# Attention over a window of 160 instead of 192 keys per entry, found in steps of 32 keys

### Which function is being tuned?

```python
def xattn(hidden_q, hidden_kv, attention_mask, position_bias, Wq, Wk, Wv, Wo):
    q = (hidden_q @ Wq).reshape(b, lq, h, dh)
    k = (hidden_kv @ Wk).reshape(b, lk, h, dh)
    v = (hidden_kv @ Wv).reshape(b, lk, h, dh)
    score = jnp.einsum('bqhd,bkhd->bhqk', q, k) * scale + position_bias
    probs = softmax(where(mask, score, -inf))
    ctx = jnp.einsum('bhqk,bkhd->bqhd', where(mask, probs, 0), v)
    return ctx.reshape(b, lq, h * dh) @ Wo

_lenS2 = 1024 - jax.random.randint(..., (2,), 0, 1024 // 4 + 1)   # drawn for each entry
mask = logical_not(arange(1024) < _lenS2)                       # (2, 512, 1024)
x = x + tanh(g_xattn) * xattn(layernorm(x), ctx, mask, bias, Wq, Wk, Wv, Wo)
x = x + tanh(g_ffn) * ffn(layernorm(x), ...)
```

### Which lines change?

The window KW goes from 192 to 160 keys and the grain of the search from 64 to 32. Context, K, the bias and the mask are held in 2 x 160 columns in place of 2 x 192. In V before its transpose and in the probabilities, entry 0 takes columns 0 to 159 and entry 1 columns 224 to 383, with 64 columns of zero between them that are written once; so the transposes, the split of V and the products with V keep their 384 columns. The branch to the tight path asks for a span of at most 160 keys.

```diff
-    KW = 192
+    KW = 160
     TAIL = KW - P
+    KS = P + 2 * TAIL
+    K_AT = (0, 2 * KS - KW)
-    TK = B * KW
+    TC = B * KW
+    TK = B * KS
     TT = TK // P
-    GRAIN = 64
+    GRAIN = 32
...
-            return probs_n[:, t % QT, t // QT * KW:(t // QT + 1) * KW]
+            return probs_n[:, t % QT, K_AT[t // QT]:K_AT[t // QT] + KW]
...
+                V.memset(probs_n[:, :, KW:K_AT[1]], 0.0)
+                V.memset(vT[:, KW:K_AT[1]], 0.0).then_inc(gap_done, 1)
...
-                        mm = project(proj_ps[0], "k", ctxT_n, slice(0, TK), n)
+                        mm = project(proj_ps[0], "k", ctxT_n, slice(0, TC), n)
...
-                        mm = project(turn_ps[0], "v", ctxT_n, slice(0, TK), n)
+                        mm = project(turn_ps[0], "v", ctxT_n, slice(0, TC), n)
...
-                        for b, rows in (((0, slice(0, P)),), ((0, slice(0, TAIL)), (1, slice(TAIL, P))), ((1, slice(0, P)),))[n]:
+                        for b, rows in (((0, slice(0, P)),), ((0, slice(0, KS - P)), (1, slice(KS - P, P))), ((1, slice(0, P)),))[n]:
...
-                    copy(vT[:, 0:TK], turn_ps[0][:, 0:TK]).then_inc(vT_sb, 1)
+                    copy(vT[:, 0:B * K_AT[1]].rearrange("p (b n) -> p b n", b=B)[:, :, 0:KW],
+                         turn_ps[0][:, 0:TC].rearrange("p (b n) -> p b n", n=KW)).then_inc(vT_sb, 1)
```

More of the change, by code:

```diff
@@ L170, in program @@
     hs1_paired = at("hs1_paired", part(X, 0, 16), [P, QT, D])
-    ctxT_n = at("ctxT_n", part(C, 0, 24), [P, 2, NC, TK], F32R)
+    ctxT_n = at("ctxT_n", part(C, 0, 24), [P, 2, NC, TC], F32R)
     hide_n = at("hide_n", part(HIDE, 4, 3), [P, T, KW], BF16)
-    kT_n = at("kT_n", part(KQ_K, 0, 3), [P, 2, TK], F32R)
+    kT_n = at("kT_n", part(KQ_K, 0, 3), [P, 2, TC], F32R)
     v_n = at("v_n", part(VV, 0, 3), [P, 2, TT, DH], F32R)
@@ L198, in program @@
     (STD, R0, V1, V2, V3, RSTD, VAR1, LOGVAR, NORM, SIG, U, GATE, COEF, TOTAL) = range(14)
-    seen = at("seen", place(0.125), [P, B, NG])
-    grain = at("grain", place(0.125), [P, 2, NG])
-    found = at("found", place(0.4375), [P, 112])
+    seen = at("seen", place(0.25), [P, B, NG])
+    grain = at("grain", place(0.25), [P, 2, NG])
+    found = at("found", place(0.8125), [P, 208])
     seen_grain, start_at, end_at = (found[:, n * B * NG:(n + 1) * B * NG] for n in range(3))
@@ L286, in start_dst_n, with start_src_n @@
             t, c = (k % 8) // 2 if k < 8 else (k - 8) // 2 if k < 14 else QT + (k - 14) // 2, 4 * (k % 2)
-            return (ctxT_n if 8 <= k < 14 else xnT_p)[:, :, c:c + 4, t * P:(t + 1) * P]
+            if 8 <= k < 14:
+                return ctxT_n[:, :, c:c + 4, CTX_COLS[t]]
+            return xnT_p[:, :, c:c + 4, t * P:(t + 1) * P]
+        CTX_COLS = (slice(0, P), slice(P, P + 2 * TAIL), slice(TC - P, TC))
+        def start_src_n(k):
+            return START_PAIRED[k % 4].rearrange("p (c n) -> p c n", n=P)[:, :, 0:2 * TAIL if k in (10, 11) else P]
         ACC = [turn_ps[0], turn_ps[1], score_half[0], score_half[1]]
@@ L386, in program @@
         pool_out = sem("pool_out")
+        gap_done = sem("gap_done")
         norm_done = sem("norm_done")
@@ L752, in attend_tight @@
                 load_ctx(1, 0, TAIL, 0, P)
-                load_ctx(1, TAIL, P - TAIL, 1, 0)
-                load_ctx(2, 0, P, 1, P - TAIL)
+                load_ctx(1, TAIL, TAIL, 1, 0)
+                load_ctx(2, 0, P, 1, TAIL)
                 load_y(1)
@@ L1356, in kq @@
                     if part_ == 0:
-                        ins = less(kT_n[:, LO, :], proj_ps[0][:, 0:TK], kT_n[:, HI, :])
+                        ins = less(kT_n[:, LO, :], proj_ps[0][:, 0:TC], kT_n[:, HI, :])
                     else:
@@ L1365, in start_group @@
                     dst = start_dst_n(k)
-                    less(dst[:, LO], START_PAIRED[k % 4].rearrange("p (c n) -> p c n", n=P), dst[:, HI]).then_inc(start_lo, 1)
+                    less(dst[:, LO], start_src_n(k), dst[:, HI]).then_inc(start_lo, 1)
                 def normal(t):
@@ L1390, in share_p @@
                     dve.wait_ge(coef_step, 4 * g + 2 * b + 2)
-                    p_b = probs_n[:, :, b * KW:(b + 1) * KW]
+                    p_b = probs_n[:, :, K_AT[b]:K_AT[b] + KW]
                     V.tensor_tensor(p_b, p_b, recip_p[:, own].unsqueeze(2).to_broadcast((P, QT, KW)), ALU.mult).then_inc(norm_done, 1)
@@ L1809, in _, with turn_blocks @@
         def _(pe):
-            def turn_blocks(dst, blocks):
+            def turn_blocks(dst, blocks, rows=P):
                 for n, blk in enumerate(blocks):
-                    last = pe.transpose(dst[:, n * P:(n + 1) * P], blk, ident[:])
+                    last = pe.transpose(dst[:, n * P:n * P + rows], blk, ident[0:rows, 0:rows])
                 return last
@@ L2191, in start_group @@
                         pe.wait_ge(ctx_load[j], DMA * (2 if j == 1 else 1))
-                        src = stage_p[j // 2][:, j % 2, :]
+                        src = stage_p[j // 2][0:2 * TAIL if j == 1 else P, j % 2, :]
                     else:
@@ L2197, in start_group @@
                     c = 4 * (k % 2)
-                    turn_blocks(START_PAIRED[k % 4], [src[:, (c + n) * P:(c + n + 1) * P] for n in range(4)]).then_inc(start_ps, 1)
+                    turn_blocks(START_PAIRED[k % 4], [src[:, (c + n) * P:(c + n + 1) * P] for n in range(4)],
+                                2 * TAIL if k in (10, 11) else P).then_inc(start_ps, 1)
                 def scores(g, t, first):
@@ L2212, in turn_v @@
                     pe.wait_ge(vT_sb, g + 1)
+                    pe.wait_ge(gap_done, 1)
                     pe.wait_ge(score_sb, T * g + T - 1)
@@ L2891, in kq @@
                     if part_ == 0:
-                        ins = copy(kT_n[:, HI, :], proj_ps[0][:, 0:TK])
+                        ins = copy(kT_n[:, HI, :], proj_ps[0][:, 0:TC])
                     else:
@@ L2898, in start_group @@
                     act.wait_ge(start_ps, k + 1)
-                    copy(start_dst_n(k)[:, HI], START_PAIRED[k % 4].rearrange("p (c n) -> p c n", n=P)).then_inc(start_hi, 1)
+                    copy(start_dst_n(k)[:, HI], start_src_n(k)).then_inc(start_hi, 1)
                 def out_n(g, b):
```

### Where does the old version spend its time?

One profiled execution on the slowest core, in us unless ns is written; L12 is line 12 of the kernel. 1 busy time (PEld: TensorE's weight loads), 2 busy tenths in 40 slices (PEclk: granted clock), 3 DMA queues, 4 the chain that ended last, 5 costly groups with the idle time before them and its releaser, 6 DMA issues.

```text
span 1353.1 us, 19525 instructions
## 1 busy us (share of the span) xinstructions
PE 1291.6 (95%) x6815; PEld 1116.2 (82%) x6815; DVE 718.8 (53%) x1457; ACT 562.5 (42%) x1156; POOL 206.7 (15%) x283
## 2 busy tenths in 40 slices
PE   2799999999999999999999999989999999999985
PEld 2689889889889988988998898868888887788864
DVE  6655555555555555555555555552222375564566
ACT  3354444445444444444444444451112143353433
POOL 0112112112111211211221121100000024003022
PEclk9899999999999999999999999989999999999988
DMA  8253454445345345434534544665555567566623
GB/s 256 68 145 113 118 166 123 115 143 142 107 135 158 113 117 161 128 107 145 148 108 126 163 117 117 211 204 201 200 189 187 174 230 282 183 242 214 236 74 127
DMA packets 195823, 212.94 MB, mean 157 GB/s; under 512 B 14595, under 2 KB 146693, under 8 KB 195589
## 3 DMA queue, kind: packets, MB, share of 16 engines
q1 hardware_dynamic: 195716, 211.61, 49.6%
HBM read 173.82 MB, written 37.75 MB: 156 GB/s over the span
## 4 chain that ended last, share of the span: by engine, by line
PE 93%; DVE 4%; issue 1%; ACT 1%; DMA 1%; DVEq 0%; POOL 0%; SPq 0%
PE proj_ps L2175 25%; PE turn_ps L1826 10%; PE proj_ps L1826 10%; PE turn_ps L2312 10%; PE score_ps L2312 9%; PE score_ps L1817 6%; PE head_ps L2231 4%; PE proj_ps L2312 3%; PE turn_ps L1812 2%; PE out_ps L2231 2%; PE score_ps L1812 2%; PE proj_ps L2354 2%; PE out_ps L2312 2%; PE head_ps L2312 2%; PE proj_ps L2290 1%; PE head_ps L2344 1%
## 5 line engine op out<-in xcount | busy, mean ns | idle before, releaser
L929 POOL TENSOR_TENSOR bias_n<-bias_n,hide_n 128x192 f32<-128x192 f32 x256 | 155.2, 628 | 706.1 <-DMA bias_n<-in_fside_Bx32xSxS_dram 654.3
L1015 DVE TENSOR_TENSOR wo_n<-wo_in,wo_n 128x1024 fp32r<-128x1024 f32 x96 | 126.7, 1321 | 217.8 <-ACT wo_n L2635 217.2
L2635 ACT ACTIVATE wo_n<-wo_in 128x1024 fp32r<-128x1024 f32 x96 | 101.7, 1059 | 253.5 <-PE out_ps L2312 139.6
L2175 PE MATMUL proj_ps<-xnT_p,wq 128*128 128x512 f32 x768 | 181.4, 392 | 1.4 <-DVE xnT_p L1015 1.4
L1826 PE MATMUL turn_ps<-ctxT_n,wv 128*128 128x384 f32 x768 | 182.2, 346 | 0.0
L2175 PE MATMUL proj_ps<-xnT_p,wq_odd 128*128 128x512 f32 x768 | 181.3, 392 | 0.0
L2175 PEld LDWEIGHTS proj_ps<-xnT_p,wq 128*128 128x128 f32 x768 | 143.0, 188 | 31.3 <-DVE xnT_p L1015 1.8
L2175 PEld LDWEIGHTS proj_ps<-xnT_p,wq_odd 128*128 128x128 f32 x768 | 143.0, 188 | 29.6
L1380 DVE CUSTOM_DVE_ANT_0 probs_n<-score_ps,bias_n 128x192 f32<-128x192 f32 x256 | 88.7, 355 | 133.1 <-PE score_ps L1817 65.8
L2911 ACT ACTIVATE probs_n<-probs_n,row 128x192 f32<-128x192 f32 x256 | 116.3, 455 | 99.2 <-DVE row L1380 99.2
L2312 PE MATMUL turn_ps<-wo_n,oT_in 128*128 128x512 f32 x576 | 149.0, 394 | 0.0
(11 more groups left out here) (230 smaller groups left out, 1584.8 us busy)
## 6 DMA issues: line engine op xcount, KB each, us to landing
wo_in<-in_L_xattn_Wo_dram SPq DMA_DIRECT2D x96, 512.0 KB, 3.8
oT_dram<-oT_n SPq DMA_DIRECT2D x64, 512.0 KB, 3.3
bias_n<-in_fside_Bx32xSxS_dram SPq DMA_DIRECT2D x256, 96.0 KB, 2.2
raw<-in_L_xattn_Wk_dram SPq DMA_DIRECT2D x32, 512.0 KB, 4.6
raw<-in_L_xattn_Wq_dram SPq DMA_DIRECT2D x32, 512.0 KB, 5.2
raw_v<-in_L_xattn_Wv_dram SPq DMA_DIRECT2D x32, 512.0 KB, 4.1
oT_in<-oT_dram SPq DMA_DIRECT2D x32, 512.0 KB, 3.9
oT_in<-oT_dram SPq DMA_DIRECT2D x64, 256.0 KB, 2.7
```

The lines of the kernel that those rows point to most:

```text
L929: nc.gpsimd.tensor_tensor(bias_n[:, n, :], bias_n[:, n, :], hide_n[:, n, :], ALU.add).then_inc(bias_masked, 1)
L1015: return V.tensor_tensor(dst, src, hi.bitcast(F32), ALU.subtract)
L2175: return pe.matmul(dst[:, 0:cols.stop - cols.start], weights[:, a, c * DH:(c + 1) * DH], src[:, b, c, cols], start=(n == 0), stop=(n == 3 ...
L2635: return A.activation(dst, src, ACT.Copy, scale=scale)
```

### What were the times without the change?

| | before |
|---|---|
| time, median of 3 runs | 1354.0 us (1353.22 to 1355.87) |
| the profiled execution: its time, its span | 1354.89 us, 1353.1 us |
| granted TensorE clock, mean | 0.983 |
| TensorE matmul / weight load busy | 95% / 82% |
| VectorE, ScalarE, GpSimd busy | 53%, 42%, 15% |
| DMA, mean | 157 GB/s |

### Did it help?

Faster: a run takes 3.3% less time than it did.

The changed kernel took 1309.98 us (median of 4 runs, 1308.26 to 1311.66) against 1354.93 us (4 runs, 1353.22 to 1357.92, the three of the table before and one more) for the kernel before. The ratio is 0.9666, with a 95% interval of 0.9643 to 0.9689: 45 us or 3.3% faster.

What follows compares the result with a forecast made beforehand. TensorE, with 93% of the chain, was taken to bound the kernel. K and V at 36 to 41 us and scores at 9 to 10 summed to 45 to 51 us off: 1305 us, 8 times in 10 between 1297 and 1316.

Steps and rivals of the forecast that it cites:

- K and V, forecast at 36 to 41 us: K and V matmuls in the heads: 64 columns fewer save 24 to 27 ns on each of 1536, 36 to 41 us.
- The lower bound of 0.37 ns a column: Low end of the column price, 0.37 to 0.42 ns, read between matmuls of 192 and 384 columns.
- Scores, forecast at 9 to 10 us if a matmul of 160 columns still shrinks: Score matmuls in the heads: 32 columns fewer save 12 to 13 ns on each of 768, 9 to 10 us.
- the alternative that the prediction set beside it: Score matmuls: a floor near 103 ns, where the weight load no longer hides, keeps their saving at zero; no separate chance.
- No other engine takes over: In a head, VectorE should still deliver the probabilities before the transposes need them, with about 1.5 us to spare.
- The first transpose was forecast at 9.4 us behind: In a head, first score to first transpose would shrink from 11.04 us to about 9.4.
- Start-up and the rest, within 1 us: Two memsets, finer search and smaller bias loads, in the start-up or off the chain: within 1 us.
- The keys might not fit in 160: One entry's keys span over 160: paired path, 256 columns, some 98 us more, 1452 us or more; slower overall 0.05.

### Why the prediction held in its total, with one term of it wrong

The prediction was 1305 us with 1297 to 1316; the kernel took 1309.98 us. The main cause of the 45 us: the K and V projections stream 64 of 384 columns less in 1536 matmuls on an engine that holds 93% of the chain. The V matmuls gave as much as the K matmuls, and the scores, which lost 32 of 192 columns, gave nothing, as they wait for weight loads. K matmuls went from 174 to 146 ns, 21.4 us over 768; the rounds of three score and three V matmuls from 858 to 775 ns, 21.2 us over 256. With the V product alone cut to 320 columns in the kernel before, the time fell by 22 us and the rounds to 772 ns, so all that the rounds gave was V's.

- **K and V, forecast at 36 to 41 us.** Right in mechanism, somewhat small: 42.6 us. The lower bound of 0.37 ns a column was the mis-sized part. It came from the slope between a K matmul of 384 columns (174 ns) and a score matmul of 192 (103 ns), and the second was no measure of streaming. K against K gives 28 ns for 64 columns, 0.44 ns each. Of the 42.6 us, 0.64 went in the start-up, where the first head's K product stands, and not in the heads as forecast.
- **Scores, forecast at 9 to 10 us if a matmul of 160 columns still shrinks.** This step failed; the alternative that the prediction set beside it, a floor from the weight load, is what happened, though at 112 ns and not 103. With the scores alone cut from 192 to 160 columns, the kernel took 1353.08 us against 1354.25 (ratio 0.9996, 0.9984 to 1.0009). Widened to 256 columns they cost 9 ns each, not 26.7. With 64 weight columns loaded in place of 128 and the same 160 streamed, which leaves out half of the scores, the round of the changed kernel fell from 775 to 697 ns and the time by 20.4 us. So behind each score matmul TensorE waited for a weight load, before and after the change: the loads there start 108 to 112 ns apart in both kernels. The Trainium skill, page "TensorE: Matmul & The Clock Gate", section "LDWEIGHTS (loading the stationary operand)", puts a load at P / 1.2 ns for P columns. By that page's figure a load of 128 columns is estimated at 107 ns and 64 columns fewer at 53 ns less; the traces agree with it (108 to 112 ns from load to load, and 55 ns less for 64 columns fewer).
- **How the step went wrong.** The rows showed 0.31 us from the first score to the first V matmul and 0.55 us from there to the next score, and each was divided by three. Loads run ahead of the matmuls, so the start of the first V matmul doesn't end the cost of the scores: in the kernel before, the second V matmul starts 196 ns behind the first, and the third 174 ns behind the second. The round of 858 ns, less three matmuls at the K spacing of 174, leaves 112 ns a score. That is well over the 94 ns that 192 columns ask for (0.42 ns a column, from Q matmuls of 512 columns at 227 ns and K matmuls of 320 at 146, and the 14 ns by which a K matmul of 384 exceeds its columns), and could have been read from the trace before.
- **No other engine takes over.** Right. In the changed kernel VectorE had the last probabilities at 520.56, 8.6 us behind the first score of the head, and the transposes began 9.7 us behind it; the chain is 93% TensorE in both kernels. The first transpose was forecast at 9.4 us behind; most of the difference is the scores' term, some 0.3 us a head.
- **Start-up and the rest, within 1 us.** The first score came 0.84 us earlier, 0.64 of it by the first K product, and the part behind the heads was 0.7 us shorter. The first head of the profiled execution before also ran at the 1.2 GHz level for a part: its granted clock was 0.52 from 72 to 74 us and 0.63 from 74 to 76, where the changed kernel's stood at 1.00. That is 4 us at a mean of 0.58, and 1.7 us of work lost at the lower level. TensorE had waited 1.87 us for VectorE up to 70.92 us, shortly before the clock fell; in the changed kernel it waited 1.98 us at the same place and kept 1.00. Such stretches move: in the runs with the narrower and the wider scores they lay at 60 to 65 us and at 74 to 80. So these 1.7 of the 45.5 us between the two spans are not shown to be the change's.
- **The keys might not fit in 160.** They did: the changed kernel ran the tight path, with score matmuls of 160 columns.

A sign of the floor itself also stood in the trace before, in the transposes of a head, which load 128 weight columns and stream only 128:

```profile
523.83 1.04 PE L1812 MATMUL turn_ps<-ident,probs_n 128*128 128x128 f32 x8
524.70 0.60 PE L1812 MATMUL score_ps<-ident,probs_n 128*128 128x128 f32 x4
```

Eight of them take 0.87 us by starts, 109 ns each, where 128 columns at 0.42 ns are 54 ns.

That the total came so near is in part luck, since two errors cancelled in part: 9 to 10 us were counted for scores that gave none, and 1.6 to 6.6 us too little for K and V. The remaining 3 us between 42.6 and the 45.5 of the spans are in the main the clock of the first head and 0.7 us behind the heads.

### What carries over to other kernels?

When a change takes columns from a matmul, compare its distance from start to start with the load of the weights that come next: a matmul that streams fewer columns than that load covers gives nothing back. Here the crossing is estimated at 235 columns for 128 weight columns (256 columns cost 121 ns each, 9 above the floor of 112, at 0.42 ns a column). Take the cost of short matmuls mixed with long ones from the whole round and subtract the long ones at the spacing that they have by themselves. Narrowing the stream is worth it only for the products that lie above the crossing. Loading half of the weight columns shortened each score matmul to 74 ns, but it did half of the work; to cover all queries takes twice the matmuls, by estimate 148 ns where one full matmul takes 112. What would use the idle columns is a product laid out to stream more behind each load, which no run here tried.

### What did the runs show of the hardware?

A start that comes earlier may save nothing. With scores at 160 columns in place of 192, the V matmuls started 0.29 us behind the first score in place of 0.31, and the round stayed at 862 ns against 858. The weight loads, which the trace draws as 190 ns each and overlapping, start 108 to 112 ns apart for 128 columns where the matmuls between them are short, in the scores and in the transposes (eight in 0.87 us) alike; their drawn duration is no price, but the difference between two of them was: 189 against 134 ns for 64 columns fewer. With 64 weight columns in the score matmuls of the changed kernel, these started 74 ns apart, but the V load behind the first V load, of 128 columns, still started 108 ns later: two scores at 74 ns, one place at 110 and 439 ns for V are the 697 ns of the round.
